# Attention scores from two-part float32r operands in half of TensorE's rows, in place of three-part bf16 operands in 72 rows

## The diff under test

Queries, keys and maxima are split in two parts of float32r instead of three of bf16. The four products of parts take 32 rows, with one row of padding and two of maxima 35. So an operand fits in half of PE's rows, and both halves (partitions 0 to 63 and 64 to 127) hold one: k_sb holds the keys twice, q_sb the even 128-query tiles in one half and the odd ones in the other. Sweep 1's tiles are reordered so that they alternate between the halves. Sweep 2's tiles become one 128-query tile by four heads, always 512 wide, alternating too (576 tiles instead of 640). A diagonal block takes two mask products over all heads instead of one for each head. The identity products in gaps are gone; those of the start (fill) stay. The third part of q (a POOL operation) and DVE's second cast of it fall away; keys and maxima are turned in float32. The query parts go to DRAM and back in 4-byte elements. Plan is told the new costs.

```diff
-PARTS = 3
+PARTS = 2
 ROWS = PARTS * PARTS * HD
-ROWS_MAX = ROWS + PARTS
-ROWS_ALL = 96
+ROWS_S1 = ROWS + 1
+ROWS_S2 = ROWS_S1 + PARTS
+SIDES = 2
+HALF = P // SIDES
...
+FIRST_HALF = alternating([t for t in sweep1_tiles() if t[0] < NT // 2])
+S1 = FIRST_HALF + alternating([t for t in sweep1_tiles() if t[0] >= NT // 2])
...
-    for s, (_, u, c, ki, w, first) in enumerate(GROUP):
-        per = 1 if w > 256 else 2
-        out += [(s, h, per) for h in range(0, GH, per)]
+    return [(s, t) for s, (_, u, c, ki, w, first) in enumerate(GROUP) for t in range(first // P, TILES)]
...
-                gap = min(later) - self.pe
-                bank_free = self.n_st < 3 or self.exp_end[self.n_st - 3] + .1 <= self.pe
-                if gap > WARM_STEP and bank_free:
-                    self.items.append(("warm", self.n_st))
-                    self.pe += WARM_STEP
-                else:
-                    self.pe = max(min(later), self.pe + 1e-6)
+                self.pe = max(min(later), self.pe + 1e-6)
...
-        q_sb = sb("q_sb", [ROWS_MAX, SLOTS, 2, GH, BLK], bf16)
-        k_sb = sb("k_sb", [ROWS_ALL, B, T], bf16)
+        q_sb = sb("q_sb", [P, SLOTS, 2, GH, QW], f32r)
+        k_sb = sb("k_sb", [P, B, T], f32r)
...
                 for e in range(heads):
-                    last = mm(ps[:, e * width:(e + 1) * width], queries[:, h0 + e, at:at + P],
-                              k_sb[0:ROWS, b, lo:lo + width], start=True, stop=not diagonal)
-                    if diagonal:
-                        last = mm(ps[:, (e + 1) * width - P:(e + 1) * width], causal16[:, :],
-                                  ident16[:, :], start=False, stop=True)
+                    last = mm(ps[:, e, :], queries[:, h0 + e, at:at + P], k_sb[g:g + ROWS_S1, b, lo:lo + width],
+                              start=(e == 0), stop=not diagonal)
+                if diagonal:
+                    for half in range(SIDES):
+                        key = width - P + HALF * half
+                        last = mm(ps[:, :, key:key + HALF], mask16[g:g + HALF, SIDES + half, :],
+                                  mask16[g:g + HALF, 0, 0:HALF].unsqueeze(1).broadcast_to([HALF, heads, HALF]),
+                                  start=False, stop=(half == 1))
...
-                for e in range(per):
-                    last = mm(ps[:, e * w:(e + 1) * w], k_sb[0:ROWS_MAX, b, P * ki:P * ki + P],
-                              q_sb[0:ROWS_MAX, slot, c, h0 + e, first:BLK],
-                              start=True, stop=ki < 4 * c)
-                    if ki >= 4 * c:
-                        last = mm(ps[:, e * w:e * w + P], ident16[:, :], causal16[:, :],
-                                  start=False, stop=True)
+                diagonal = TILES * c + t == ki
+                ps = st[n % 3][:, :].rearrange("p (h t) -> p h t", h=GH)
+                last = mm(ps, k_sb[g:g + ROWS_S2, b, P * ki:P * ki + P], q_sb[g:g + ROWS_S2, slot, c, :, at:at + P],
+                          start=True, stop=not diagonal)
+                if diagonal:
+                    for half in range(SIDES):
+                        seen_by = HALF * (half + 1)
+                        last = mm(ps[:, :, 0:seen_by], mask16[g:g + HALF, half, :],
+                                  mask16[g:g + HALF, SIDES + half, 0:seen_by].unsqueeze(1)
+                                  .broadcast_to([HALF, GH, seen_by]), start=False, stop=(half == 1))
...
-            def warm(n):
-
-                exp_until(n - 2)
-                for e in range(WARM_FILL):
-                    mm(st[n % 3][:, e * P:(e + 1) * P], ident16[:, :], ident16[:, :], start=True, stop=True)
```

More of the change, by code:

```diff
@@ L17 @@
 UNITS = B * GROUPS
-PARTS = 3
+PARTS = 2
 ROWS = PARTS * PARTS * HD
-ROWS_MAX = ROWS + PARTS
-ROWS_ALL = 96
+ROWS_S1 = ROWS + 1
+ROWS_S2 = ROWS_S1 + PARTS
+SIDES = 2
+HALF = P // SIDES
+QW = BLK // SIDES
+QT = TILES // SIDES
+MAXIMA = PARTS * GH * TILES // SIDES
+PLACED = (0, 2, 1, 3)
+Q_STORED = 16 * SIDES * PARTS
 NT = T // P
@@ L44, in constants @@
     c[:, C_NSIN:C_NSIN + P] = -np.sin(turn)
-    c[:, C_CAUSAL:C_CAUSAL + P] = np.where(j[:, None] > j[None, :], HIDE, 0.0)
+    causal = np.where(j[:, None] > j[None, :], HIDE, 0.0)
+    for half in range(SIDES):
+        for n, rows in enumerate((np.eye(P), causal)):
+            at = C_MASK + P * (SIDES * n + half)
+            c[:, at:at + P] = np.tile(rows[HALF * half:HALF * (half + 1)], (SIDES, 1))
     return c.astype(np.float32)
@@ L58, in sweep1_tiles, with alternating @@
     return out
-S1 = sweep1_tiles()
+def alternating(tiles):
+    sides = [[t for t in tiles if t[0] % SIDES == g] for g in range(SIDES)]
+    sides.sort(key=len)
+    out = []
+    for pair in itertools.zip_longest(sides[1], sides[0]):
+        out += [t for t in pair if t is not None]
+    return out
+FIRST_HALF = alternating([t for t in sweep1_tiles() if t[0] < NT // 2])
+S1 = FIRST_HALF + alternating([t for t in sweep1_tiles() if t[0] >= NT // 2])
 N1 = len(S1)
-N1_HALF = sum(t[0] < NT // 2 for t in S1)
+N1_HALF = len(FIRST_HALF)
 def s1_order():
@@ L160, in at, with on_pe, on_side @@
         self.events.append((when, next(self.order), what))
+    def on_pe(self, took):
+        self.pe = max(self.pe, *self.side_free) + TURN + took
+        self.side_free = [self.pe + TURN] * SIDES
+    def on_side(self, g, took, last):
+        self.side_free[g] = max(self.pe, self.side_free[g]) + took
+        self.pe = max(self.pe, self.side_free[g] - last)
+        return self.side_free[g]
     def on_dve(self, ready, took):
@@ L392, in build @@
                 self.run_job(min(jobs))
-            elif s1 is not None and s1 <= self.pe:
+            elif s1 is not None and s1 <= self.pe and not (
+                    st is not None and st <= self.pe and self.s2_starts() < self.s1_starts()):
                 self.run_s1()
@@ L419, in macaron_program @@
     f32, bf16 = mybir.dt.float32, mybir.dt.bfloat16
-    i32 = mybir.dt.int32
+    i32, f32r = mybir.dt.int32, mybir.dt.float32r
     ALU, ACT, AX = mybir.AluOpType, mybir.ActivationFunctionType, mybir.AxisListType
@@ L423, in macaron_program @@
     out_blk = out.rearrange("b (h n p) c -> (b h) p n c", n=TILES, p=P)
-    q_dram = nc.dram_tensor("q_parts_dram", [B, 2, GROUPS, PARTS, HD * GH, BLK], bf16, kind="Internal").ap()
+    q_dram = nc.dram_tensor("q_parts_dram", [B, 2, GROUPS, SIDES, PARTS, HD * GH, QW], f32, kind="Internal").ap()
     start = start_items()
@@ L440, in macaron_program @@
         const = sb("const", [P, C_ALL])
-        ident, cos, sin, nsin, causal = (
-            const[:, c:c + P] for c in (C_ID, C_COS, C_SIN, C_NSIN, C_CAUSAL))
-        ident16 = sb("ident16", [P, P], bf16)
+        ident, cos, sin, nsin = (const[:, c:c + P] for c in (C_ID, C_COS, C_SIN, C_NSIN))
         ones16 = sb("ones16", [P, P], bf16)
-        causal16 = sb("causal16", [P, P], bf16)
+        mask16 = sb("mask16", [P, 2 * SIDES, P], bf16)
         wr, wi = sb("wr", [P, D]), sb("wi", [P, D])
@@ L463, in twice @@
             return [sb(f"{name}{m}", shape, dt) for m in range(2)]
-        o_sb, mT = twice("o_sb", [P, 512]), twice("mT", [PARTS * GH * NT, P], bf16)
+        o_sb, mT = twice("o_sb", [P, 512]), twice("mT", [SIDES * 2 * MAXIMA, P])
         rec = sb("rec", [P, GROUPS, NT * 2])
@@ L553, in store_q @@
                 sp.wait_ge(q_ready, seen(q_ready))
[L554 to L557, removed]
+                for g in range(SIDES):
+                    for a in range(PARTS):
+                        sp.dma_start(q_dram[j // 2, j % 2, :, g, a, :, :], q_parts[side("q", j)][:, a, g, :]
+                                     ).then_inc(q_stored, 16)
             def load_half(u, c):
[L561 to L564, removed]
+                for g in range(SIDES):
+                    src = q_dram[u // GROUPS, c, u % GROUPS, g]
+                    dst = q_sb[HALF * g:HALF * g + ROWS, u % SLOTS, c, :, :].rearrange("p h t -> p (h t)")
+                    sp.dma_start(dst.bitcast(f32),
+                                 src.rearrange("a (d h) t -> (a d) (h t)", h=GH).unsqueeze(0)
+                                 .broadcast_to([PARTS, PARTS * HD, GH * QW])
+                                 ).then_inc(q_loaded[u % SLOTS][c], 16)
             def load_q(u, c):
-                sp.wait_ge(q_stored, 16 * PARTS * (2 * (u // GROUPS) + c + 1))
+                sp.wait_ge(q_stored, Q_STORED * (2 * (u // GROUPS) + c + 1))
                 if u >= SLOTS:
@@ L576, in max_rows @@
                 slot = u % SLOTS
[L577 to L582, removed]
+                for g in range(SIDES):
+                    row = HALF * g + ROWS_S1
+                    if part == 2:
+                        sp.dma_start(q_sb[row:row + PARTS, slot, :, :, :].rearrange("a c h t -> a (c h t)").bitcast(f32),
+                                     mT[turn][2 * MAXIMA * g:2 * MAXIMA * (g + 1), :]
+                                     ).then_inc(max_loaded[slot], 16)
+                    else:
```

(149 more changed lines are left out.)

112 lines of the change are left out of this document (47 added, 65 removed).

## What the kernel has to compute

```python
x = x + 0.5 * ffn(layernorm(x))           # ffn: real part of ifft(fft(x) @ a sparse complex 128x128 weight), + bias
h = layernorm(x)
latent = h @ Wc_down                      # (.., 64)
q = (latent @ Wq_up).reshape(B, T, 16, 8)
k, v = split(latent @ Wkv_up)             # 8 columns each
att = softmax(where(causal, einsum('bthd,bsd->bhts', q, k) / sqrt(8), -inf))
x = x + einsum('bhts,bsd->bthd', att, v).reshape(B, T, 128) @ Wc_proj
x = x + 0.5 * ffn(layernorm(x))
```

## Where the time went without the edit

| | before |
|---|---|
| median of 3 runs, us | 604.93 (604.57 to 605.65) |
| span of the profiled execution, us | 606.1 |
| PE busy, us | 578.7 (95%) |
| PEld busy, us | 325.6 (54%) |
| DVE busy, us | 477.9 (79%) |
| ACT busy, us | 383.4 (63%) |
| POOL busy, us | 106.7 (18%) |
| chain that ended last, by engine | PE 84%, ACT 7%, DVE 5% |
| PE lines on that chain | o_ps 22%, s1p L724 21%, st L748 20%, masks L752 and L727 5% each, identity L760 2% |
| DMA | 18.67 MB, 31 GB/s |

### Its profile

The page is one execution under the profiler, slowest core; times in us unless marked ns, Lnnn a source line. Parts: engine busy times, 40 slices in busy tenths (PEclk is TensorE's granted clock), DMA queues, the critical chain, the costliest instruction groups (busy, mean ns, idle before and its releaser), DMA issues.

```text
span 606.1 us, 13190 instructions
## 1 busy us (share of the span) xinstructions
PE 578.7 (95%) x5101; PEld 325.6 (54%) x5101; DVE 477.9 (79%) x1186; ACT 383.4 (63%) x834; POOL 106.7 (18%) x383
## 2 busy tenths in 40 slices
PE   7867999999999999999999999999999999999998
PEld 6754664645454555555464645555555545553347
DVE  3747698988899899997989899988788979874113
ACT  2323227685677487785778685867585776767851
POOL 4203031020021242210212314100003030101200
PEclk7769599999999999999999999999999999998999
DMA  6011101000100110011000110111000100000000
GB/s 182 4 60 55 80 18 46 3 21 21 68 23 21 30 40 21 19 49 40 22 21 21 48 38 4 38 49 40 6 38 3 38 3 18 3 2 2 18 1 19
DMA packets 16977, 18.67 MB, mean 31 GB/s; under 512 B 2427, under 2 KB 14555, under 8 KB 16915
## 3 DMA queue, kind: packets, MB, share of 16 engines
q1 hardware_dynamic: 16243, 17.47, 8.7%
q10 hardware_dynamic: 672, 0.36, 0.2%
HBM read 11.90 MB, written 5.24 MB: 28 GB/s over the span
## 4 chain that ended last, share of the span: by engine, by line
PE 84%; ACT 7%; DVE 5%; issue 2%; DMA 1%; POOL 0%; ACTq 0%; SPq 0%; DVEq 0%
PE o_ps L774 22%; PE s1p L724 21%; PE st L748 20%; PE st L752 5%; PE s1p L727 5%; PE misc L655 4%; ACT probs L868 4%; PE st L760 2%; PE misc L650 2%; ACT z L850 2%; DVE mx_pair L1037 1%; PE misc L685 1%; DMA wkv<-in_w_kv 1%; DVE mx L1037 1%; ACTq L826 0%
## 5 line engine op out<-in xcount | busy, mean ns | idle before, releaser
L868 ACT ACTIVATE probs<-st 128x512 f32<-128x512 f32 (+2 forms) x640 | 311.5, 565 | 146.7 <-PE st L752 99.8
L1037 DVE TENSOR_REDUCE mx_pair<-s1p 128x1 f32<-128x512 f32 (+3 forms) x432 | 261.1, 660 | 40.8 <-PE s1p L724 25.2
L724 PE MATMUL s1p<-k_sb,q_sb 72*128 72x512 bf16 (+3 forms) x768 | 226.0, 334 | 4.2 <-issue 3.1
L748 PE MATMUL st<-q_sb,k_sb 75*128 75x512 bf16 (+3 forms) x768 | 221.3, 330 | 4.5 <-ACT probs L868 2.2
L774 PE MATMUL o_ps<-probs,v_sb 128*32 128x512 f32 (+3 forms) x1536 | 145.0, 495 | 0.0
L1037 DVE TENSOR_REDUCE mx<-s1p 128x2 f32<-128x256 f32 (+2 forms) x192 | 104.2, 594 | 22.5 <-PE s1p L727 21.4
L724 PEld LDWEIGHTS s1p<-k_sb,q_sb 72*128 72x128 bf16 x768 | 74.9, 100 | 81.6 <-DVE mx_pair L1037 25.2
L748 PEld LDWEIGHTS st<-q_sb,k_sb 75*128 75x128 bf16 x768 | 74.1, 98 | 73.6 <-ACT probs L868 28.6
L752 PE MATMUL st<-causal,ident 128*128 128x128 bf16 x512 | 102.5, 221 | 0.0
L727 PE MATMUL s1p<-ident,causal 128*128 128x128 bf16 x512 | 101.8, 223 | 0.0
L774 PEld LDWEIGHTS o_ps<-probs,v_sb 128*32 128x32 f32 x1536 | 40.2, 109 | 68.3 <-issue 60.3
(11 more groups left out here) (115 smaller groups left out, 366.5 us busy)
## 6 DMA issues: line engine op xcount, KB each, us to landing
q_sb<-q_parts_dram SPq DMA_DIRECT2D x31, 288.0 KB
q_parts_dram<-q_parts SPq DMA_DIRECT2D x24, 128.0 KB
x_sb<-in_x SPq DMA_DIRECT2D x8, 256.0 KB, 4.6
out<-out_sb SPq DMA_DIRECT2D x8, 256.0 KB, 2.3
q_sb<-mT SPq DMA_DIRECT2D x14, 24.0 KB
const<-in_consts SPq DMA_DIRECT2D x1, 320.0 KB, 5.0
q_sb<-q_parts SPq DMA_DIRECT2D x5, 32.0 KB
q_sb<-q_parts ACTq DMA_DIRECT2D x4, 32.0 KB
```

Source lines behind the costliest of these rows:

```text
L724: last = mm(ps[:, e * width:(e + 1) * width], queries[:, h0 + e, at:at + P], k_sb[0:ROWS, b, lo:lo + width], start=True, stop=not diagonal)
L748: last = mm(ps[:, e * w:(e + 1) * w], k_sb[0:ROWS_MAX, b, P * ki:P * ki + P], q_sb[0:ROWS_MAX, slot, c, h0 + e, first:BLK], start=True, st ...
L868: nc.scalar.activation(probs[:, s % PROBS, h0:h0 + per, 0:w], st[n % 3][:, 0:per * w].rearrange("p (e w) -> p e w", e=per), ACT.Exp, scale ...
L1037: v.tensor_reduce(dst, s1p[n % 3][:, 0:heads * width].rearrange("p (e w) -> p e w", e=heads), axis=AX.X, op=ALU.max, negate=True).then_inc ...
```

## Expected

The prediction took PE to bound the kernel from 60 to 540 us, with DVE the next limit. It summed 605 - 28 (middle) - 5 (ends) = 572 us, range 546 to 604 us.

## Measured

Change in run time: +24.4%.

| | before | after |
|---|---|---|
| median of 4 runs, us | 605.3 (604.6 to 607.0) | 766.0 (748.1 to 785.8) |
| ratio | | 1.244, 95% interval 1.234 to 1.253 |
| span of the profiled execution, us | 606.1 | 746.2 |
| mean granted TensorE clock | 0.966 | 0.760 |
| time at the lower of the clock's two levels (half speed), us | 44 | 361 |

Two of the four runs after had a lower clock still (0.71 and 0.73; 786 and 773 us); the ratio, and what is compared with the kernel after from here on, goes by the other two, 748.1 and 758.8 us. The kernel is a quarter slower where it was forecast 5% faster. Time at the lower level is added up over all of the clock's records, which reach up to 2 us past the last instruction.

The account below looks back on a forecast made before the run.

Parts of the forecast that it names:

- a rival for the case that PE would idle: Most of the run: unfilled PE gaps lower the granted clock to 0.79; time about 625 us; slower in all: chance 0.26.
- two-pass product: Score products: a float32r product runs in two instructions or passes, like float32, making the kernel slower; slower in all: 0.26.
- slow case: Whole kernel: with the clock at 0.79, the halves' gain is eaten and masks' extra columns add; about 625 us.
- DVE is the next limit, 92 to 94% busy: Middle stretch: DVE's 576 maxima of 0.68 us set a floor of some 420 us; 420 / 0.93 = 452 us, gain 28.
- Half of 253 us goes: Score products in both sweeps: two halves of the rows working at once remove some 125 of about 253 us on PE.
- the gain of 33 us: Whole kernel: 28 us from the middle and 5 from the ends, taking 605 us to 572.
- the ends change little: First 60 us and last 66 us: little change, 2 us gained at the start and perhaps 3 at the end.
- the 5 us of gain: Both ends: perhaps 3 us at the end from a faster sweep 2, and 2 more from the start.

## Review

### Why the prediction was wrong

The main cause of the measured outcome is TensorE's granted clock. After the change its mean is 0.76 instead of 0.97, with 361 us of the profiled run at the lower level (1.2 GHz) instead of 44. It falls because the score products occupy 33 to 35 of PE's rows where they occupied 72 to 75: with zeros added up to 62 and 64 rows, and nothing else changed, the clock was 0.87, the lower level lasted 175 us, and the kernel took 671.5 us instead of 748.1 and 758.8. What keeps the clock at 0.87 there is open in the main: with products put into the gaps as well it was 0.91 (124 us at the lower level), and no run took the rest apart.

- **How much is the clock.** The new kernel with 33 and 35 rows and with 62 and 64 (spans 746.2 and 670.7 us, 361 and 175 us at the lower level) give 0.41 us for each us at the lower level. The same two with products put into the gaps (784.4 and 657.6 us, 428 and 124 us) give 0.42. Both lines come to 600 to 606 us at no time at the lower level. From 361 us down to the 44 us of the kernel before is 0.41 x 317 = 130 us, of a difference between the spans of 140. This is an estimate from four runs, and no run held the new kernel at full clock throughout. The slope is the new kernel's: the old one without its identity products had 85 us at the lower level instead of 44, and its span grew by 5 us only.
- **The prediction named the clock, but tied it to the wrong thing.** This is the step that failed first: it took the lower clock as a rival for the case that PE would idle, by the first 60 us (0.79 with PE busy 44 of 60 us), and gave it 625 us and, together with a two-pass product, a chance of 0.26; the forecast itself left the clock as it was. But PE was busy 59.95 of 60 us in the stretch from 120 to 180 us, where the clock was 0.67. And the missing identity products are a small part: the old kernel without them took 612.8 us, 0.9% more than with them, at a clock of 0.93 instead of 0.97; with such products put back, the new one had a clock of 0.705 to 0.746 and took 773.0 us at best. Only where the rows were filled with zeros did products in the gaps help, from 0.87 to 0.91. The Trainium skill, on the page "TensorE: Matmul & The Clock Gate", section "What's actually happening", says that the clock is set "based on how busy the PE has been recently". Busy by the profile's rows is not what counted here: from 120 to 180 us PE was busy 59.81 us before, at a clock of 1.00, and 59.95 us after, at 0.67.
- **The price of a low clock was too small.** The prediction's slow case let the halves' gain be eaten and arrived at 625 us. The products with v slow down at half clock too: in the trace after, the 900 records at full clock take 0.131 us for 512 columns, start to next start, and the 636 at half clock 0.219. For the 441 columns that those 636 have on average it comes to an extra of some 48 us, for a part that the change doesn't touch.
- **"DVE is the next limit, 92 to 94% busy" was wrong.** The forecast took a PE with half of its score products gone to leave DVE as the limit of the middle stretch, at 452 us. DVE was busy 434 of 620 us in the middle, 70%. Its 0.68 us for a maximum was right, and so was the work that it would have.
- **"Half of 253 us goes" was wrong too, even at full clock.** The forecast halved the 253 us that PE spends on score products, because two halves would work at once. Float32r products do run in one instruction and the halves do work at once, as forecast; two starts lie within 12 ns in 198 of the 803 places where one score product follows another. But start to next start, waits included, a score product costs 0.24 us for 512 columns at full clock (s1p 92.8 us for 506 records of 392 columns on average, st 103.0 us for 430 of 512), as it did before (0.23 and 0.24). Three things show in the rows. In runs of five 512-wide score products the quickest quarter is 0.14 to 0.17 us apart, not 0.11, with weight loads of 0.18 us and more. Masks cost at full clock what they cost before: 0.064 and 0.125 us for 736 and 256 of them, 79 us, against 0.071 and 0.081 us for 512 each, 78 us. And PE now waits for banks: 31% of the tiles (265 of 852) whose first product starts at full clock start within 0.12 us of the end of the maximum or exponential that frees their bank, 13% before (159 of 1231). How these three share it was not taken apart by a run. By the line, an estimate, the new kernel at the clock of before would take 600 + 0.41 x 44 = 618 us where 572 was forecast: the gain of 33 us isn't there, and the lower clock adds about 130 us to that.
- **That the ends change little** was about right for the start, where the first 60 us hold 34.2 us of DVE's work instead of 34.6. The last 66 us hold less, 17.1 us of DVE's work instead of 20.8 and 33 of ACT's instead of 38, at a clock of 0.71 instead of 0.97, so the 5 us of gain that were put there did not come.

### What to carry to other kernels

Before you cut the rows that a product uses, or put two small products side by side, look at the granted clock: work that keeps PE busy all the time, but in few of its rows, can run at half clock. If the rows are free, fill them with zeros: that alone gave back some 82 of 148 us here, though the new kernel was still 10% slower than the old one. Keep products of the same height together, and check in the trace that a halved operation also halves the distance from start to start.

### What the runs showed of the hardware that was not expected

- Zeros in 29 added rows of each score product raised the mean clock from 0.76 to 0.87. The added rows hold zeros in q and ones in k.
- In the old bf16 kernel, cutting the score products from 72 and 75 rows to 40 and 43 took the clock from 0.97 to 0.63, with the identity products in place and PE busy 987 of 990 us in the middle. The same run made 2222 changes between products in at most 64 rows and in 128, so the fall isn't shown to be the rows' alone.
- Changing between products in half of the rows and products in all 128 costs some 0.11 us each time (162 ns instead of 58 from a mask to a score product at full clock). The Trainium skill says on the page "TensorEngine Tiling (Array Packing)", section "Key Properties", that a change of the tiling mode drains the engine; the trace agrees, in that this distance is 104 ns longer.
- The same page of the Trainium skill says in that section that tiles work independently of each other. The trace agrees for the starts, at 316 us both halves start together, but the 512-wide products of both halves together came one each 0.14 to 0.17 us, where 0.218 is the distance in all rows.
